# A perceiver block on one core: expert routing in two batches, a spectral matrix from folded weights, and another order of the last stage

### Which function is being tuned?

```
x = x + geglu(layernorm(x), ctx)          # ctx is w1, v1 and w2 of a gated layer
x = x + attention(layernorm(x))           # 16 heads, rms norm of q and k, rope, causal
x = x + moe(layernorm(x))                 # 32 experts, top 2, capacity 77 rows, 512 -> 2048 -> 512
x = x + cross_attention(layernorm(x), ctx)
x = x + retention_and_ffn(x)              # group norms, decayed attention, 512 -> 1024 -> 512
x = x + real(ifft(fft(x) @ (Wr + i*Wi))) + bias
```

### What was edited?

The routing becomes a generator `route(part)` on PE, DVE, ACT and POOL. `BATCHES` cuts the tiles into 0 to 5 and 6 to 7; batch 0 runs within `PLAN_B` at the end of stage A, as r, and batch 1 after `routed(7)`. The counting matmuls take 192 and 64 columns for 256, and POOL's 16 indirect DMAs are issued as 12 and 4. The weights Wr and Wi are folded on DVE into even and odd halves in `folds`, called in `scored(7)`; since M's first product is symmetric in the folded index, two chunks do for four, and the second product has 20 matmuls for 32. `lasts` is called ahead of `phase_c`. `PLAN_C`, `PLAN_Y` and `PLAN_Z` change places of pieces.

```diff
+        PLAN_B = "zwwrmrzzrm"
+        CUT = NT - 2
+        BATCHES = ((0, CUT), (CUT, NT))
-        PLAN_C = ("ct" "cct" "cct" "cc"
+        PLAN_C = ("ct" "ccct" "cct" "c"
                   "ct" "ccth" "ccth" "cth" "c"
-                  "ct" "cct" "cct" "ctt" "c"
-                  "ctt" "cct" "ccc" "ct")
+                  "ct" "ccct" "cct" "ct"
+                  "ct" "ccct" "ct" "cctt")
...
-        PLAN_Z = "tutuuutuututut" "uuuuuuuu"
+        PLAN_Z = "tututuuuutuututu" "uuuuuu"
...
-            interleave("zwwmzzm", z=attended(NT - 1), w=routed(NT - 2), m=spectral)
+            interleave(PLAN_B, z=attended(NT - 1), w=routed(NT - 2), m=spectral, r=route(0))
             run(routed(NT - 1))
+            run(route(1))
...
-            for dst, src in ((Wr_sb, Wr), (C_sb, dftC), (Wi_sb, Wi), (S_sb, dftS)):
-                sp.dma_start(dst, rows(src)).then_inc(dft_in, 16)
+            for dst, src, done in ((Wr_sb, Wr, Wr_in), (Wi_sb, Wi, Wi_in), (C_sb, dftC, dft_in), (S_sb, dftS, dft_in)):
+                sp.dma_start(dst, rows(src)).then_inc(done, 16)
...
+            def route(part):
+                yield
+                yield
+                pool.wait_ge(idx_rdy, 2 * part + 2)
...
+                for i in range(*BATCHES[part]):
+                    for k in range(2):
+                        pool.indirect_dma_start(
...
+            def folds():
+                for even, odd, w, w_in in ((We_r, Wo_r, Wr_sb, Wr_in), (We_i, Wo_i, Wi_sb, Wi_in)):
+                    dve.wait_ge(w_in, 16)
+                    TT(even[:, :, 1:HF], w[:, :, 1:HF], w[:, :, D - 1:HF:-1], ALU.add).then_inc(W_fold, 1)
+                    TT(odd[:, :, 1:HF], w[:, :, 1:HF], w[:, :, D - 1:HF:-1], ALU.subtract).then_inc(W_fold, 1)
+                    dve.tensor_copy(even[:, :, 0:1], w[:, :, 0:1]).then_inc(W_fold, 1)
+                for odd, other, sign in ((Wo_r, Wi_sb, 1.0), (Wo_i, Wr_sb, -1.0)):
+                    TS(odd[:, :, 0:1], other[:, :, HF:HF + 1], sign, None, ALU.mult).then_inc(W_fold, 1)
...
                 TS(ms, ms, 1.0 / DH, RMS_EPS, ALU.mult, ALU.add).then_inc(ms_rdy, 1)
+                if isinstance(i, int) and i == NT - 1:
+                    folds()
                 yield
...
+                pe.wait_ge(oh_rdy, part + 1)
+                ohs = t_a[:, a:b].rearrange("p i e -> p (i e)")
+                at = counts_at(part)
+                for n, m in enumerate((tri_sb, ones_sb)):
+                    pe.matmul(ps[:, 5, at[n]:at[n + 1]], m, ohs, start=True, stop=True).then_inc(cnt_ps, 1)
...
             for m in range(KD):
...
-                product(2 * (m % 2), [(ATr, chunk(m), C_sb)])
-                product(2 * (m % 2) + 1, [(ATi, chunk(m), S_sb)], m_ps)
+                half = 2 * (m % 2)
+                group(ps[:, half, 0:HD], [(ATr[:, k, chunk(m)], C_sb[:, k, :]) for k in range(KH)]
+                      + [(ATi[0:1, 0, chunk(m)], C_sb[0:1, KH, :])])
+                group(ps[:, half + 1, 0:HD], [(ATi[:, k, chunk(m)], S_sb[:, k, :]) for k in range(KH)], m_ps)
...
-            phase_c(pe, head, cross, tail, None, None, lasts)
+            lasts()
+            phase_c(pe, head, cross, tail, None, None)
```

More of the change, by code:

```diff
@@ L176, in perceiver_kernel @@
         rM = Region(ring_off[1][0], RW)
-        ATr, ATi, tmpM = rM.take(KD, D), rM.take(KD, D), rM.take(2, HD)
-        W = Region(work_off, work_size)
+        KH, HF = KD // 2, D // 2
+        ATr, ATi, tmpM = rM.take(KH, D), rM.take(KH, D), rM.take(2, HD)
+        rM = Region(work_off, work_size)
+        We_r, We_i, Wo_r, Wo_i = (rM.take(KD, HF) for _ in range(4))
+        W = Region(work_off + 4 * KD * HF, work_size - 4 * KD * HF)
         prob, t_a, t_b, oh1, oh2, cnt = (W.take(NT, E) for _ in range(6))
@@ L348, in first_at, with counts_at, phase_a @@
                 eng.wait_ge(s, value)
-        def phase_a(eng, gated, scored, attended, routed, spectral, my, per):
+        def counts_at(part):
+            a, b = BATCHES[part]
+            return 2 * a * E, (a + b) * E, 2 * b * E
+        def phase_a(eng, gated, scored, attended, routed, spectral, my, per, route):
             run(gated(0))
@@ L686, in spectral, with route @@
                 yield
+            def route(part):
+                a, b = BATCHES[part]
+                act.wait_ge(pr_sub, part + 1)
+                act.activation(prob[:, a:b], t_a[:, a:b], ACT.Exp).then_inc(pr_exp, 1)
+                yield
+                yield
+                yield
             def gated(i):
@@ L837, in tail @@
                                    ).then_inc(ssq_rdy, 1)
-                act.activation(w.v1, ps[:, w.b5, :], ACT.Copy).then_inc(v1_rdy, 1)
+                act.activation(w.v1, ps[:, w.b5, :], ACT.Copy)
                 act.wait_ge(nrm_rdy, i + 1)
@@ L879, in lasts_turned @@
                                ).then_inc(clT_rdy, 1)
-                return {}
-            phase_c(act, head, cross, tail, None, None, lasts_turned)
+            lasts_turned()
+            phase_c(act, head, cross, tail, None, None)
         @block.vector
@@ L1050, in _ @@
-            dve.wait_ge(cnt_ps, 2)
-            tot = ps[:, 5, 0:NT * E].rearrange("p (i e) -> p i e", e=E)
-            for i in range(1, NT):
-                step(TT(off_sb[:, i, :], off_sb[:, i - 1, :], tot[:, i - 1, :], ALU.add))
-            step(TT(cnt, off_sb, ps[:, 4, 0:NT * E].rearrange("p (i e) -> p i e", e=E), ALU.add))
-            for k, oh in enumerate((oh1, oh2)):
-                step(TT(t_b, oh, cnt, ALU.mult))
-                step(dve.reduce_sum(pos[:, k, :], t_b, AX.X))
-            step(TS(val, pos, float(CAP), None, ALU.is_lt))
@@ L1068, in _ @@
-            dve.wait_ge(idx_rdy, 2)
-            spectral_chunk(3)
+            TT(fold_sb, fold_sb, id_sb[:, q4[3]], ALU.add).then_inc(moe_set, 1)
             for m in range(KD):
@@ L1300, in spectral_chunk @@
             def spectral_chunk(m):
-                for half, (f0, f1) in enumerate(((C_sb, S_sb), (S_sb, C_sb))):
+                for half, (wr, f0, wi, f1) in enumerate(((We_r, C_sb, We_i, S_sb), (Wo_r, S_sb, Wo_i, C_sb))):
                     n = 2 * m + half
@@ L1304, in spectral_chunk @@
                         pe.wait_ge(at_sb, 2 * (n - 1))
-                    product(2 * half, [(Wr_sb, chunk(m), f0)])
-                    product(2 * half + 1, [(Wi_sb, chunk(m), f1)], at_ps)
+                    product(2 * half, [(wr, chunk(m), f0)])
+                    product(2 * half + 1, [(wi, chunk(m), f1)], at_ps)
             def spectral():
-                pe.wait_ge(dft_in, 16 * 4)
+                pe.wait_ge(W_fold, 8)
+                pe.wait_ge(dft_in, 16 * 2)
                 spectral_chunk(0)
@@ L1491, in _ @@
             rows_in(0, 0, 0)
-            pe.wait_ge(fold_set, 1)
+            pe.wait_ge(moe_set, 2)
             for s in range(2):
```

160 lines of the change are left out of this document (88 added, 72 removed).

### What does the profiler show before the change?

How to read it: one execution, slowest core, us unless ns; L and a number is a source line. 1 busy time by engine, 2 the same in 40 slices (tenths; PEclk the granted TensorE clock), 3 DMA queues, 4 the chain that set the end, 5 groups by cost and what they waited for, 6 DMA issues and landing times.

```text
span 2094.4 us, 37583 instructions
## 1 busy us (share of the span) xinstructions
PE 1946.4 (93%) x15760; PEld 996.3 (48%) x15760; DVE 695.6 (33%) x1500; ACT 542.0 (26%) x1113; POOL 195.7 (9%) x182
## 2 busy tenths in 40 slices
PE   5888887999999999999997999999999999999976
PEld 2444464333333333333334656575666666565543
DVE  2666651122111211112122433334433333333322
ACT  1333211222222222222111233232323333232320
POOL 1122203000000000000003000000000000000000
PEclk8899998999999999999998999999999999999987
DMA  9544136999999999999975030000000100000000
GB/s 344 210 161 161 60 128 259 391 396 390 378 391 377 380 361 380 377 378 378 364 285 176 22 105 18 27 21 27 21 17 21 26 22 21 27 11 26 11 1 10
DMA packets 86296, 374.96 MB, mean 179 GB/s; under 512 B 7782, under 2 KB 25702, under 8 KB 53432
## 3 DMA queue, kind: packets, MB, share of 16 engines
q1 hardware_dynamic: 79544, 355.71, 44.5%
q0 software_dynamic: 6656, 17.77, 2.4%
HBM read 357.73 MB, written 16.45 MB: 179 GB/s over the span
## 4 chain that ended last, share of the span: by engine, by line
PE 69%; issue 19%; POOL 4%; DVE 4%; ACT 2%; DMA 1%; SPq 1%; another core or an unknown queue 0%; POOLq 0%; DVEq 0%; ACTq 0%
PE ps L1284 25%; PE ps L1462 16%; PE ps L1444 16%; POOL arena L540 4%; PE ps L1669 2%; PE ps L1452 2%; PE ps L1470 1%; DMA arena<-in_wproj0T 1%; PE ps L1590 1%; ACT arena L718 1%; PE ps L1344 1%; PE ps L1433 1%; PE ps L1374 1%; PE ps L1549 1%; PE ps L1611 1%
## 5 line engine op out<-in xcount | busy, mean ns | idle before, releaser
L1284 PE MATMUL ps<-arena 128*128 128x512 f32 (+3 forms) x3208 | 909.1, 440 | 26.1 <-ACT arena L661 8.5
L1284 PEld LDWEIGHTS ps<-arena 128*128 128x128 f32 x3208 | 548.0, 194 | 353.0 <-issue 291.2
L1462 PE MATMUL ps<-arena 128*32 128x512 f32 x3072 | 373.6, 594 | 0.0
L1444 PE MATMUL ps<-arena 128*32 128x512 f32 x3072 | 363.9, 596 | 0.7 <-issue 0.6
L540 POOL TENSOR_TENSOR arena<-arena 128x1 f32<-128x1 f32 (+3 forms) x80 | 128.3, 1604 | 1111.5 <-DVE arena L898 635.9
L1082 DVE COPY arena<-ps 128x512 f32<-128x512 f32 x96 | 66.4, 692 | 482.6 <-PE ps L1462 482.6
L1444 PEld LDWEIGHTS ps<-arena 128*32 128x32 f32 x3072 | 109.2, 109 | 226.0 <-issue 226.0
L1462 PEld LDWEIGHTS ps<-arena 128*32 128x32 f32 x3072 | 100.3, 109 | 198.2 <-issue 195.7
L768 ACT ACTIVATE arena<-ps 128x512 f32<-128x512 f32 x96 | 57.3, 597 | 353.0 <-PE ps L1444 353.0
L1181 DVE TENSOR_REDUCE arena<-ps 128x1 f32<-128x257 f32 x128 | 54.2, 424 | 154.7 <-PE ps L1549 152.6
L798 ACT ACTIVATE arena<-ps,arena 128x257 f32<-128x257 f32 x128 | 60.7, 477 | 141.4 <-PE ps L1284 141.4
(11 more groups left out here) (194 smaller groups left out, 1313.2 us busy)
## 6 DMA issues: line engine op xcount, KB each, us to landing
arena<-in_w SPq DMA_DIRECT2D x64, 4096.0 KB, 13.8
arena<-in_ctxT SPq DMA_DIRECT2D x8, 2056.0 KB, 7.9
arena<-in_ctxT SPq DMA_DIRECT2D x32, 514.0 KB, 3.7
arena<-in_ctx SPq DMA_DIRECT2D x8, 2048.0 KB
xe_rows<-arena SPq DMA_DIRECT2D x8, 616.0 KB
arena<-in_b POOLq DMA_DIRECT2D x32, 154.0 KB, 7.5
arena<-xe_rows SPq DMA_DIRECT2D x32, 154.0 KB
y_rows<-arena POOLq DMA_DIRECT2D x32, 154.0 KB, 6.2
```

Source lines behind the costliest of these rows:

```text
L1284: ins = pe.matmul(dst, lhsT, rhs, start=(n == 0), stop=(n == len(pairs) - 1))
L1444: ins = pe.matmul(ps[q4[n], t, :], xeT[s][:, k, q4[t]], w1_sb[s][:, k, n * D:(n + 1) * D], start=(k == 0), stop=(k == KD - 1))
L1462: ins = pe.matmul(ps[q4[n], ST + t, :], hT[s][:, t, c, q4[n]], w2_sb[s][:, n * HB + c, :], start=(c == 0), stop=(c == HB - 1))
```

### How fast was the old version?

| | us |
|---|---|
| median of 3 runs (2095.14 to 2098.06) | 2095.78 |
| the profiled execution | 2095.99 |
| its span in the trace | 2094.4 |
| PE busy in the span | 1946.4 |
| DVE, ACT, POOL busy | 695.6, 542.0, 195.7 |
| chain that ended last: share of PE, of "issue" | 69%, 19% |

### Faster or slower?

Faster: a run takes 1.1% less time than it did.

| | before | changed |
|---|---|---|
| median, us (4 runs each) | 2096.80 | 2074.30 (2071.69 to 2075.67) |
| ratio, 95% interval | | 0.989 (0.9878 to 0.9903) |
| the profiled execution and its span | 2095.99, 2094.4 | 2075.67, 2073.9 |
| PE, DVE, ACT, POOL busy | 1946.4, 695.6, 542.0, 195.7 | 1934.6, 704.7, 556.9, 196.9 |

The change makes the kernel 22.5 faster, 1.1%. I had forecast 32 (2064); 2074.3 lies in the range, but a third of the gain is missing. To find where, I follow PE's timeline in both traces through points that every version has, and take the difference at each.

A forecast was written before the change was run, and what follows sets the result against it. The chain of waits was PE for 69% and "issue" for 19%, so gains lay where PE stood still or ran slowly. -7 - 11.5 - 5 - 8.5 = -32 from 2095.99 gave 2064, range 2046 to 2080.

The forecast's parts named there:

- Part two: Start of stage C: `lasts` ahead, earlier first softmax and faster query product, -11.5 (between -3 and -13).
- the rival, with 0.17: Stage C: signals to DVE and ACT come only after POOL's gathers, so `lasts` gives -3; 2072.5, chance 0.17.
- Part one: Last gate to first expert: folds, routing and earlier rows of experts, -7 (between -3 and -16).
- My 0.37 of 0.51: Tile 7's group norm: a DVE sum lost 0.37 of 0.51 beside a POOL power, so folds and power take turns.
- the rival of 8.5: Stage A: DVE and POOL lock whole instructions, so folds cost 8.5, not 5.3; 2067, chance 0.10.
- Part three: The loop's new order: removed PE waits against new waits for ACT, -5 (between 0 and -15).
- Part four: The last two tails: pieces reordered to fill PE's waits and avoid slow products, -8.5 (between -4 and -11.5).
- the -4.1 and -2.2 of the sum: Last tails: tile 7's output product ahead of tile 6's layer-norm transposes, -4.1 for the wait, -2.2 by the clock.
- the feared pause: Last tails, bad bound -4: the new order has a pause of 3 elsewhere and the clock falls there.
- The group norm's -1: Last tails: the group norm no longer has additions ahead of it on DVE, about -1.
- the rival without it: Start of experts: rows needn't wait for w2(0), land at about 325, gain -16; 2055, chance 0.12.
- the slower one: Loop, layer norm at t15: its cover falls away, each of six passes loses 5.9; 2099, chance 0.03.

The follow-up runs named there:

- lasts_back: Changed kernel with `lasts` put back behind the head, gathers still indirect: 2077.33 us, ratio 0.990 against the kernel before.
- old_loop: Changed kernel with `PLAN_C` and `PLAN_Y` as before the change: 2077.65 us, ratio 0.9904 against the kernel before.
- rows_first: Changed kernel with the rows of experts 0 and 1 issued ahead of w2(0): 2072.35 us, ratio 0.9879 against the kernel before.
- gathers_later: Changed kernel with the 14 gathers of tiles 1 to 7 issued behind stage C's first softmax: 2079.38 us, ratio 0.991 against the kernel before.
- gathers_paced: Changed kernel with gathers of tiles 2 to 7 spread in pairs over the first tile's cross attention: 2072.32 us, ratio 0.9876 against the kernel before.
- gathers_behind: Changed kernel with four gathers in a row behind each of the first three softmaxes: 2063.67 us, ratio 0.9839 against the kernel before.
- loop_spread: Changed kernel with pieces in the last two rows of `PLAN_C` moved to cover PE's waits for ACT: 2058.32 us, ratio 0.9813 against the kernel before.

### Why was the prediction right and wrong?

**Part two is the step that failed**: "-11.5 (between -3 and -13)" for `lasts`, measured -1.2. I took the 12.4 up to the first softmax as the price of `lasts` behind the head. From first expert to first transposes it takes 802.4 before, 794.1 with plain gathers and `lasts` still behind the head, and 789.7 with plain gathers and `lasts` ahead: 8.3 belong to the gathers and 4.4 to `lasts`, by one trace each (lasts_back, which has both as before, takes 803.5, so about 1 is noise). The change took away the smaller cause alone, and the freed time went into the wait that stood beside it: the gathers end at the same time after the first expert, and the transposes behind the softmax start 1.2 earlier.

The rows for it were there, and I misread two. PE, DVE and ACT in the timeline before:

```profile
1122.18 5.98 PE L1284 MATMUL ps<-arena 128*128 128x128 f32 x32 [0.69 <-ACT arena L661]
...
1129.66 0.69 DVE L1165 TENSOR_TENSOR arena<-ps,arena 128x512 f32<-128x512 f32 x1 [8.14 <-PE ps L1284]
...
1131.10 0.28 ACT L878 ACTIVATE arena<-ps 128x128 f32<-128x128 f32 x1 [8.97 <-remote]
```

The query product takes 5.98; the 7.45 of the chain runs on to DVE's start, 1.5 after its end. So 2.1 of it is a slow product, and the rest was already a late signal. And I had the rival, with 0.17 and a gain of 3, and held against it that DVE and ACT worked in between. They did, but late: DVE took the query product 1.5 after its end, ACT the turned rows of `lasts` 2.6 after PE had them (1128.5). The "unknown" of 6.59, with another 1.46 right ahead of the first maximum, ends where the gathers do and should have counted for more.

**Part one was right in size, -8.6 for -7, by an account that was partly off.** The order of the queue came out: 335.05 for rows forecast at 334.2 (2.3 less in equal time). But folds and routing were 3.5 cheaper than forecast, and the transfers 2.0 longer: from the end of the gate to the rows 32.6 (302.45 to 335.05) for 30.6 (303.6 to 334.2). The folds cost 2.6 up to the transposes of q and k (267.46 - 262.55 - 2.3), near the lower bound of 2.2, where I had taken 5.3. Here a power and a sum didn't pass one after the other: the power lost 0.9 with all folds beside it and nothing with half of them, and the folds lost nothing. My 0.37 of 0.51 was no measurement: it came from a line through two other sizes. By the Trainium skill ("SBUF — State Buffer", section "Who interferes with whom") each would have blocked the other for whole instructions; in these traces neither did, so the rival of 8.5 falls. What was late was what the folds pushed back, tile 5's logits and with them tile 6's values on PE. The first routing batch cost 0.8 up to the gate, for 1.6.

**Part three, -4.7 for -5, is right by a cancellation.** The added waits are 10.6 in six passes, for 10.8 in the sum. But two passes lost 1.7 each at the lower clock, which I had not costed, and before had lost 2.9 to "issue", of which the change has 0.2 and old_loop nothing. The order alone is worth 1.5 in the traces and 2.9 in the times, too little for these times to tell.

**Part four, -8.3 for -8.5, is right by a cancellation too.** The output product ahead of the transposes gave 6.3, the -4.1 and -2.2 of the sum. The gain of q, k and v was used up by the feared pause: 3.21 ahead of the retention, and at the lower clock the retention in 1.94 for 1.04 and the second feed-forward half in 5.41 for 3.71, so that the last retention product stands 33.6 after the group sums for 33.4 before. The group norm's -1 didn't come. In their place 2.3 came at the lines that I had only in the good bound or not at all: the first feed-forward product (7.41 for 9.03) and the last product with M (5.49 for 6.13). No run undoes this part alone; it rests on the two traces.

So the total lies in the range with one part of four lost, and the other three met their numbers partly by luck: in each of them errors of opposite sign took up most of each other.

The rows did wait for w2(0) (rows_first), so the rival without it falls, and so does the slower one: the wait at t15 is not among PE's waits of the loop.

### What carries over to other kernels?

Where a chain holds "unknown" or "issue" time, look which other engine's activity ends with it before pricing the edit next to it: work that is freed beside such a wait is taken by the wait. In this kernel indirect DMAs did least harm in short bursts, beside long matmuls and well ahead of code that is dense in small ones. In a written-out order, between a producer and a consumer count the pieces by their time, not by their number: 0.79 of small matmuls didn't cover 1.51 of ACT, one piece more did.

### What did the hardware show?

**PE runs short of something while POOL issues indirect DMAs.** From the first of a row of them to PE's first stall PE gets through a like number of matmuls: 68 in gathers_later, 77 in lasts_back, 71 with the scatters beside M in the change (297.07 to 314). (In lasts_back a wait of 1.06 comes after 40, where PE needs ACT's copy of the turned rows.) Then it advances by one to three at the pace of the DMAs, without a semaphore to wait for. But in gathers_paced the first gap comes only 7 and 9 matmuls after the first issue of a pair, within 64 short ones, so the number is no fixed stock; four in a row beside matmuls of 257 and 512 columns left no gap (gathers_behind). It reads like a supply of instructions to PE that waits for POOL, but no row shows one, so this stays an interpretation; and that DVE's maxima come late although PE's scores are over ("remote" in the change) isn't explained by it.

**A pause of 0.69 can cost 1.7 more.** In the change, equal pauses in equal passes were followed by the lower granted clock in two passes and by the full one in others: a mean clock of 0.68 from 1429.8 to 1435.2, and of 1.00 from 1661.1 to 1665.0. In loop_spread neither these pauses nor the lower clock behind them are left. What decides between the two passes and the others is not shown.
